# The gate's two best of eight experts by match-and-replace in place of indices and comparisons

## The diff under test

The scores are halved as they leave PSUM, and are written twice: to SBUF, and to a free part of the gate's own PSUM bank. `max` gives the eight scores of a token in descending order. `match_replace` is then given a row of eight values to look for, the two best scores and six marks of 3.0e38, in 14 values, the eight scores and six marks; what it finds becomes 0. So `others` holds the scores without the two best, and the scores less `others` are the weights, which are written twice again, to SBUF and over the scores in PSUM. The copies and the subtraction that make the two parts of the weight for TensorE read PSUM. `iota`, its load, the indices and the comparisons go; the gate has 6 steps in place of 9.

```diff
-            TOP_STEPS = 9
+            TOP_STEPS = 6
...
-                twice = weight[:, par].rearrange("p c (o e) -> p c o e", o=1).to_broadcast([P, C, 2, E])
+                in_bank = gate_bank[f][:, 3 * P:3 * P + C * E].rearrange("p (c e) -> p c e", c=C)
+                twice = in_bank.rearrange("p c (o e) -> p c o e", o=1).to_broadcast([P, C, 2, E])
                 if n == 0:
-                    last = nc.vector.tensor_tensor(score[:], gate_bank[f][:, P:2 * P].rearrange("p (c e) -> p c e", e=GATE_PAD)[:, :, 0:E],
-                                                   bg[:, :].rearrange("p (o e) -> p o e", o=1).to_broadcast([P, C, E]), ALU.add)
+                    for dst in (score[:, :, 0:E], in_bank):
+                        last = nc.vector.scalar_tensor_tensor(out=dst,
+                                                              in0=gate_bank[f][:, P:2 * P].rearrange("p (c e) -> p c e", e=GATE_PAD)[:, :, 0:E],
+                                                              scalar=0.5, in1=half_bg[:, :].rearrange("p (o e) -> p o e", o=1).to_broadcast([P, C, E]),
+                                                              op0=ALU.mult, op1=ALU.add)
                 elif n == 1:
                     settled(dve)
                     for c in range(C):
-                        last = nc.vector.max(best[:, c, :], score[:, c, :])
+                        last = nc.vector.max(best[:, c, 0, 0:E], score[:, c, 0:E])
                 elif n == 2:
                     settled(dve)
                     for c in range(C):
-                        last = nc.vector.max_index(best_at[:, c, :], best[:, c, :], score[:, c, :])
+                        last = nc.vector.match_replace(out=others[:, c, :], in_to_replace=best[:, c, :, 0:TOP],
+                                                       in_values=score[:, c, :], imm_value=0.0)
                 elif n == 3:
-                    last = nc.vector.tensor_copy(first_at[:], best_at[:, :, 0:TOP])
+                    nc.vector.tensor_tensor(weight[:, par], in_bank, others[:, :, 0:E], ALU.subtract).then_inc(s["weight"], 1)
+                    last = nc.vector.tensor_tensor(in_bank, in_bank, others[:, :, 0:E], ALU.subtract)
                 elif n == 4:
-                    for m in range(TOP):
-                        last = nc.vector.tensor_tensor(hit[:, m], every, wide(first_at[:, :, m:m + 1]), ALU.is_equal)
-                elif n == 5:
-                    last = nc.vector.tensor_tensor(hit[:, 0], hit[:, 0], hit[:, 1], ALU.add)
-                elif n == 6:
-                    last = nc.vector.scalar_tensor_tensor(out=weight[:, par], in0=hit[:, 0], scalar=0.5, in1=score[:],
-                                                          op0=ALU.mult, op1=ALU.mult)
-                elif n == 7:
                     last = nc.vector.tensor_copy(hi.bitcast(F32R), twice)
                 else:
                     last = nc.vector.tensor_tensor(lo.bitcast(F32R), twice, hi, ALU.subtract)
```

More of the change, by code:

```diff
@@ L41 @@
 GATE_PAD = 32
+MARKS = E - TOP
+MARK = 3.0e38
 PARTS = 3
@@ L54, in build @@
 def build(nc, x_in, w_q, w_qs, w_k, w_ks, w_v, w_o, w_gate, b_gate, w1_in, b1_in, w2_in, b2_in,
-          cos_in, sin_in, mask_in, ident_in, iota_in, pad_in, b2_rows_in, out):
+          cos_in, sin_in, mask_in, ident_in, pad_in, b2_rows_in, out):
     ctx = ExitStack()
@@ L78, in build @@
         ident, ident_bf = sb("ident", [P, P]), sb("ident_bf", [P, P], BF16)
-        iota = sb("iota", [P, E])
+        half_bg = sb("half_bg", [P, E])
         def norm_buffers(n):
@@ L91, in build @@
         gate_sb = sb("gate_sb", [P, P])
[L92 to L95, removed]
+        score, others = sb("score", [P, C, E + MARKS]), sb("others", [P, C, E + MARKS])
+        best = sb("best", [P, C, E // TOP, E + TOP])
         weight = sb("weight", [P, 2, C, E])
@@ L132, in build @@
         set_up = sem("set_up")
-        ident_ready = sem("ident_ready")
+        ident_ready, half_bias = sem("ident_ready"), sem("half_bias")
         padded = sem("padded")
@@ L157, in build @@
         waits_met = sem("waits_met")
-        N_W_GATE, N_W1, N_W2, N_B2, N_W_QK, N_W_ATTN = 16 * 4, 16 * 2, 16, 16 * (C + 1), 16 * len(QK), 16 * 5
+        N_W_GATE, N_W1, N_W2, N_B2, N_W_QK, N_W_ATTN = 16 * 3, 16 * 2, 16, 16 * (C + 1), 16 * len(QK), 16 * 5
         block = ctx.enter_context(nc.Block())
@@ L217, in _ @@
             sp.dma_start(bg[:], b_gate).then_inc(w_gate_in, 16)
-            sp.dma_start(iota[:], iota_in).then_inc(w_gate_in, 16)
             sp.dma_start(x[:, C:2 * C, :], x_in[1].rearrange("(c p) d -> p c d", p=P)).then_inc(x_second, 16)
@@ L793, in _ @@
             BIAS_AT = 2
-            def wide(ap):
-                return ap.to_broadcast([P, C, E])
-            TOP_STEPS = 9
+            TOP_STEPS = 6
             def top_two(f, g, par, n):
@@ L805, in top_two @@
                     dve.wait_ge(s["score_psum"], g + 1)
-                elif n == 8:
-                    dve.wait_ge(s["weight"], g + 1)
-                    dve.wait_ge(s["top_step"], (TOP_STEPS - 2) * (g + 1))
-                elif n == 7:
-                    dve.wait_ge(s["weight"], g + 1)
-                else:
-                    dve.wait_ge(s["top_step"], (TOP_STEPS - 2) * g + n)
-                every = iota[:, :].rearrange("p (o e) -> p o e", o=1).to_broadcast([P, C, E])
+                else:
+                    dve.wait_ge(s["top_step"], (TOP_STEPS - 1) * g + n)
                 hi, lo = weight_parts[:, :, :, 0, :], weight_parts[:, :, :, 1, :]
-                twice = weight[:, par].rearrange("p c (o e) -> p c o e", o=1).to_broadcast([P, C, 2, E])
+                in_bank = gate_bank[f][:, 3 * P:3 * P + C * E].rearrange("p (c e) -> p c e", c=C)
+                twice = in_bank.rearrange("p c (o e) -> p c o e", o=1).to_broadcast([P, C, 2, E])
                 if n == 0:
-                    last = nc.vector.tensor_tensor(score[:], gate_bank[f][:, P:2 * P].rearrange("p (c e) -> p c e", e=GATE_PAD)[:, :, 0:E],
-                                                   bg[:, :].rearrange("p (o e) -> p o e", o=1).to_broadcast([P, C, E]), ALU.add)
+                    for dst in (score[:, :, 0:E], in_bank):
[3 more added lines that the diff above has]
+                                                              op0=ALU.mult, op1=ALU.add)
                 elif n == 1:
@@ L841, in top_two @@
                     last = nc.vector.tensor_tensor(lo.bitcast(F32R), twice, hi, ALU.subtract)
-                last.then_inc(s["weight"] if n == 6 else s["weight_parts"] if n == 8 else s["top_step"], 1)
+                last.then_inc(s["weight_parts"] if n == TOP_STEPS - 1 else s["top_step"], 1)
             def rotate(j, n, pj=pj):
@@ L877, in ffn_step @@
                             last.then_inc(s["taken"], 1)
-                        if has_next and e >= E - 2:
+                        if has_next and 0 <= C * (e - E + 2) + c < TOP_STEPS:
                             top_two(f, g + 1, 1 - par, C * (e - E + 2) + c)
@@ L896, in ffn_step @@
                         rotate(g - 1, e - 4)
-                    if e == E - 1 and has_next:
-                        top_two(f, g + 1, 1 - par, TOP_STEPS - 1)
             for f in range(2):
@@ L903, in _ @@
             nc.vector.memset(wg[:, E:GATE_PAD], 0.0).then_inc(ident_ready, 1)
+            nc.vector.memset(score[:, :, E:E + MARKS], MARK)
+            nc.vector.memset(best[:, :, 1:E // TOP, 0:TOP], MARK)
             dve.wait_ge(x_first, 16)
@@ L920, in _ @@
             dve.wait_ge(w_gate_in, N_W_GATE)
+            nc.vector.tensor_scalar(half_bg[:], bg[:], 0.5, None, ALU.mult).then_inc(half_bias, 1)
+            dve.wait_ge(half_bias, 1)
             for n in range(TOP_STEPS):
@@ L1213 @@
         "ident": np.eye(P, dtype=np.float32),
-        "iota": whole(np.broadcast_to(np.arange(E, dtype=np.float32), (P, E))),
         "pad": pad_rows(),
```

## The program it belongs to

```python
x = x + 0.5 * ffn(layernorm(x))      # x: 8 x 512 x 128
x = x + attention(layernorm(x))      # 16 heads of 8, causal
x = x + 0.5 * ffn(layernorm(x))      # the same weights again

def ffn(xf):                         # 8 experts, the 2 best of each token
    scores = xf @ W_gate + b_gate
    topk_val, topk_idx = top_k(scores, 2)
    w = einsum('nk,nke->ne', topk_val, one_hot(topk_idx, 8))
    h = relu(einsum('nd,edh->neh', xf, W1) + b1)
    y = einsum('neh,ehd->ned', h, W2) + b2
    return einsum('ned,ne->nd', y, w)
```

## Baseline

| | |
|---|---|
| median of 3 runs | 631.46 us (629.32 to 632.47) |
| the profiled execution | 629.69 us, span 628.0 us |
| busy over the span | TensorE 91%, VectorE 84%, ScalarE 58%, GpSimd 39% |
| busy in 88 to 112 us (first feed-forward layer) | TensorE 21.52, VectorE 21.03, ScalarE 12.75, GpSimd 12.47 of 24 us |
| busy in 540 to 560 us (second one) | TensorE 19.07, VectorE 16.20, ScalarE 12.28, GpSimd 2.64 of 20 us |
| chain that ended last | TensorE 59%, VectorE 25% of the span; the comparisons of line 832 alone 2% |

### Profiler output for the unedited kernel

The page is one execution under the profiler, slowest core; times in us unless marked ns, Lnnn a source line. Parts: engine busy times, 40 slices in busy tenths (PEclk is TensorE's granted clock), DMA queues, the critical chain, the costliest instruction groups (busy, mean ns, idle before and its releaser), DMA issues.

```text
span 628.0 us, 15300 instructions
## 1 busy us (share of the span) xinstructions
PE 569.8 (91%) x4144; PEld 360.4 (57%) x4144; DVE 526.8 (84%) x2248; ACT 367.1 (58%) x708; POOL 242.8 (39%) x495
## 2 busy tenths in 40 slices
PE   2988988988986789999999999999998899999997
PEld 1876867866874334434444444434433387888886
DVE  4889889879887999899998989899994278888886
ACT  3554645545531467666676767767675655555552
POOL 2126635635633654445443444445443311111110
PEclk9999988989996699999999999999998999999999
DMA  9831011066066113222322223322000000000001
GB/s 244 209 69 51 2 50 50 0 133 118 0 131 121 51 41 78 79 59 64 76 77 63 66 65 77 77 61 56 1 3 3 2 1 18 17 17 17 17 18 33
DMA packets 27046, 36.33 MB, mean 58 GB/s; under 512 B 6680, under 2 KB 21016, under 8 KB 26776
## 3 DMA queue, kind: packets, MB, share of 16 engines
q1 hardware_dynamic: 24632, 34.70, 23.2%
q10 hardware_dynamic: 2368, 1.12, 0.6%
HBM read 27.02 MB, written 8.39 MB: 56 GB/s over the span
## 4 chain that ended last, share of the span: by engine, by line
PE 59%; DVE 25%; issue 9%; ACT 4%; DVEq 1%; DMA 1%; POOL 0%; SPq 0%; ACTq 0%; POOLq 0%
PE bank L348 12%; PE bank L474 9%; PE bank L460 9%; PE bank L440 8%; DVE bank L952 6%; PE bank L334 4%; PE bank L335 4%; PE bank L336 4%; DVE acc L873 3%; PE bank L313 3%; ACT prob L690 2%; PE bank L484 2%; DVE row_max L952 2%; DVE hit L832 2%; DVE x L873 1%
## 5 line engine op out<-in xcount | busy, mean ns | idle before, releaser
L952 DVE CUSTOM_DVE_ANT_0 bank<-bank,mask 128x512 f32<-128x512 f32 (+3 forms) x512 | 237.5, 519 | 20.2 <-PE bank L440 17.8
L690 ACT ACTIVATE prob<-bank 128x512 f32<-128x512 f32 x320 | 178.1, 597 | 81.6 <-PE bank L460 77.3
L1103 POOL TENSOR_SCALAR_AFFINE_SELECT prob<-prob 128x256 f32<-128x256 f32 x256 | 99.7, 406 | 143.2 <-ACT prob L690 142.2
L440 PE MATMUL bank<-kst,qst 96*128 96x512 bf16 (+3 forms) x512 | 125.5, 309 | 11.2 <-DVE row_max L952 5.9
L873 DVE SCALAR_TENSOR_TENSOR acc<-bank,weight,acc 128x128 f32<-128x128 f32 x384 | 111.2, 343 | 27.4 <-PE bank L348 25.1
L460 PE MATMUL bank<-qst,kst 128*128 128x512 bf16 (+3 forms) x512 | 124.5, 306 | 5.2 <-ACT prob L690 4.8
L348 PEld LDWEIGHTS bank<-w,hidden 128*128 128x128 f32 x768 | 99.2, 193 | 10.1 <-issue 2.2
L614 ACT ACTIVATE hidden<-bank,b 128x512 f32<-128x512 f32 x96 | 65.7, 690 | 64.7 <-PE bank L336 64.5
L348 PE MATMUL bank<-w,hidden 128*128 128x128 f32 x768 | 103.1, 278 | 0.4 <-DVE acc L873 0.4
L474 PE MATMUL bank<-prob,v_win 128*9 128x512 f32 (+3 forms) x1024 | 93.1, 438 | 0.1
L460 PEld LDWEIGHTS bank<-qst,kst 128*128 128x128 bf16 x512 | 40.5, 98 | 84.9 <-ACT prob L690 57.7
(11 more groups left out here) (99 smaller groups left out, 721.2 us busy)
## 6 DMA issues: line engine op xcount, KB each, us to landing
kst<-qk_parts_dram SPq DMA_DIRECT2D x96, 96.0 KB
qk_parts_dram<-qk_parts SPq DMA_DIRECT2D x48, 128.0 KB, 2.3
qst<-qk_parts_dram SPq DMA_DIRECT2D x64, 64.0 KB
qst<-qk_parts_dram SPq DMA_DIRECT2D x32, 96.0 KB
qst<-qk_parts_dram SPq DMA_DIRECT2D x64, 32.0 KB
out<-x SPq DMA_DIRECT2D x8, 256.0 KB, 2.3
qst<-in_pad SPq DMA_DIRECT2D x2, 896.0 KB
kst<-in_pad SPq DMA_DIRECT2D x2, 896.0 KB
```

The lines of the kernel that those rows point to most:

```text
L440: last = nc.tensor.matmul(sm[S_USES[k]][:, col:col + width], qst[par][0:MAX_ROW, h, i * P:(i + 1) * P], kst[par][0:MAX_ROW, h, 0:width], s ...
L690: nc.scalar.activation(prob[t % 2][:, k * T:(k + 1) * T], st[k % 2][:, :], ACT.Exp, scale=SCALE).then_inc(st_taken, 1)
L952: last = nc.vector.tensor_tensor_reduce(out=scores, in0=scores, in1=mask[:, T - width:T], scale=1.0, scalar=NEG, op0=ALU.add, op1=ALU.max, ...
L1103: nc.gpsimd.affine_select(out=out, in_=out, compare_op=ALU.is_ge, fill=0.0, base=0, pattern=pattern, channel_multiplier=-1).then_inc(causa ...
```

## On the chip

Faster: a run takes 3.7% less time than it did.

The kernel takes 607.27 us (607.19 to 608.06, 4 runs), against 630.87 us (629.32 to 632.47, 4 runs) for the kernel before. The ratio is 0.9631, with a 95% interval of 0.9611 to 0.9651. The profiled execution has a span of 606.3 us, against 628.0 us.

A forecast was written before the change was run, and what follows sets the result against it. TensorE and VectorE were taken to set the pace in turns in the first feed-forward layer, TensorE waiting for VectorE at block ends. 15 us there plus 3.5 us in the last stage gave 631.5 - 18.5 = 613 us, range 606 to 622.

The forecast's parts named there:

- Held until GpSimd's instruction is over: First-layer gate: two comparisons (2.05 us) and a small copy (0.99 us) wait for GpSimd's instruction; removing both saves 3.04 us per block.
- TensorE's idle time caps part of it: First layer, six blocks with both attention projections and a successor: TensorE's 2.31 us idle limits the gain to 2.5 us each, 15 us.
- a clock that falls less: TensorE's granted clock falling less after a shorter wait could give some more; no size given, not in the sum.
- 3.5 us in the last stage: Last stage, where nothing is held: about 0.5 us per block goes, seven times, 3.5 us.
- The index search becomes a match-replace that costs the same: In the gate: each index search, 158 ns, becomes a match-replace taken to cost the same.
- The way to a slower kernel: Match-replaces or operations behind them held by GpSimd, about 1 us more in six blocks: 637 us; chance of slower 0.03.
- The sum: Whole kernel: 631.5 - 18.5 = 613 us, with the attention stage unchanged.

## Review

### Why the prediction was right in its mechanism, and short in its size

**The main cause.** In the first layer two small VectorE steps per block, the pair of comparisons (2.05 us) and a copy (0.99 us), waited for GpSimd operations of about 1.17 us to end. In an earlier block, while GpSimd was idle, the same steps took 0.28 and 0.18 us. With the indices and comparisons kept, and only their operands moved to PSUM, the kernel took 612.44 us against 629.46; its block of the first layer fell from 22.99 to 20.08 us, of the 19.76 us that the whole change reaches. The prediction said this, and it was right. The Trainium skill, SBUF — State Buffer, "Who interferes with whom", says that a VectorE instruction with two SBUF inputs contends with a GpSimd instruction that reads SBUF, and so does one in a mode that uses both ports, which a copy within SBUF can enter. The traces agree: in each of the six blocks of the kernel before the comparisons and the copy last to within 0.07 us of the end of a GpSimd operation, and with the copy alone reading SBUF again in the kernel after it took 0.73 us instead of 0.21.

**"Held until GpSimd's instruction is over", of the comparisons and the copy.** Right, but the two comparisons were held by two operations in turn, not by one. Where the two subtractions of the kernel after were given two SBUF inputs, each took 1.2 us, and ended 0.05 to 0.07 us after a GpSimd operation of its own. With only the comparisons relieved, the hold went to the sum and the product behind them (0.47 and 0.94 us, both with two SBUF inputs), and the kernel took 617.91 us: each step of this kind that comes while GpSimd works has to be relieved to be rid of it.

**"TensorE's idle time caps part of it", 2.5 us per block, 15 us in six.** The prediction let TensorE's idle time, 2.31 us in one block, cap the 3.04 us taken from VectorE at 2.5. This is the term that was mis-sized: it measured 3.24 us per block, 19.4 us. What the shorter gate gives by itself came near the forecast: the stretches with the gate became 17.2 us shorter over the six blocks (2.9 per block), and the two behind each of them 1.1 us longer together, 16.1 us or 2.7 per block. The cap hardly showed, as VectorE was busy nearly all of these stretches. The other 3.3 us are TensorE's clock. The prediction named a clock that falls less as a possible extra, and left it out of the sum. Before, the clock fell behind four of the six waits: in one, TensorE was busy 1.11 of 3.42 us while it waited, and then ran 4.07 us at a granted clock of 0.58, that is, part of them at 1.2 of 2.4 GHz. TensorE makes up that arrear in the next stretch, when VectorE waits for it: 9.05 to 9.55 us, against 8.38 us behind a wait of the same kernel after which the clock had stayed at 1.00. After, the clock is 1.00 all along (0.95 and 1.00 over the six blocks), and that stretch takes 8.39 to 8.42 us.

**"3.5 us in the last stage".** Measured: 3.19 us, 0.46 per block, where GpSimd holds nothing. It comes by the shorter search: with match-replace and two SBUF inputs in the subtractions the block takes 14.79 us, with the comparisons and PSUM inputs 15.26 us.

**"The index search becomes a match-replace that costs the same".** 0.15 us against 0.16 us each; right. The way to a slower kernel, that match-replaces or what follows them are held as well, did not come about: they took 0.15 us while a GpSimd operation was running.

**The sum.** Forecast: -18.5 us. In the two profiled executions, -19.4 and -3.2 us, less about 1 us lost at the start and in attention, which gives -21.7 us of span. The median moved from 630.87 to 607.27 us; 613 us was 6 us too high. The kernel before spreads over 3 us, and its median was 629.46 us when it was run beside the experiments.

### What to carry to other kernels

A small VectorE step that is several times as long in one stage as in another may be waiting for something: put its end beside the ends of GpSimd's operations. Where they agree, one input in PSUM (here the gate's own bank had room) brings it down, at the price of a short extra step where the value is wanted in SBUF too (0.19 us here). But each step with two SBUF inputs, and each copy within SBUF, that comes while GpSimd works has to be treated, or the wait moves to the next one. And where TensorE's clock falls behind such a wait, the gain is larger than the wait that is taken away (here by 3.3 us in six blocks).

### What the runs showed that was not expected

- A held VectorE step got in between two GpSimd operations that follow each other without a gap: with the copy of the kernel after reading SBUF again, beside GpSimd operations from 93.13 to 94.30 and from 94.26, it ended at 94.35. I had expected it to wait through both, 1.8 us instead of 0.73.
- An addition of a constant to 128x4 values, one SBUF input and 0.17 us elsewhere, took 0.39 to 1.03 us in the six blocks of the kernel after, and ended with a GpSimd operation (in one block at 96.38 and 96.36). So a step with one SBUF input was held as well, small as it is, and part of the wait is left in the kernel after.
- The length of TensorE's wait alone does not decide whether its clock falls. In the kernel before a wait of 2.30 us was followed by a granted clock of 1.00, and one of 2.31 us, two blocks later, by 0.58 for 4.07 us. With only the comparisons relieved it fell to 0.69 behind a wait of 1.67 us, and with the two subtractions reading SBUF it stayed at 1.00 behind waits of 1.53 and 1.76 us. What decides it was not tried.
